# A chunked gated delta rule and an expert layer on one core: blockwise 16x16 inversion, ScalarE's x*sigmoid(x), and a new order of the work between heads

## The edit

The gating of q, k, v and z is one ScalarE instruction, Silu, in place of tanh on ScalarE and a product on VectorE; constants that held factors of 2 follow, and the expert layer does the same with its gates. The decays get a second buffer, and their loading, masking and exponentials come earlier. The inversion of the 16x16 blocks inverts all four 4x4 blocks of the diagonal at once, then merges them to 8x8 and to 16x16 with small products (`u01 = u00 @ n01 @ u11`). In the first step of the recurrence VectorE, not ScalarE, copies the solved values (vn). The order is new: the projections of q and k of head n+2 stand in steps 0 and 1 of the recurrence, those of z in steps 2 and 3, the v transposes of head n+1 ahead of the output, and the first two v projections of head n+2 within the output.

```diff
-QKJ, VJ, TR_QK, GRAM, TR_V, ZJ, JOBS_A = 0, 8, 12, 16, 28, 44, 24
+QKJ, VJ, TR_QK, GRAM, TR_V, ZJ, JOBS_A = 0, 12, 16, 20, 32, 52, 24
...
-CONV_STEPS, BASE_STEPS = 2 * 8, 2 * BLK - 4
+CONV_STEPS, BASE_STEPS = 2 * 8, 12
 
 GROUPS = (0, 2, 1, 3)
+Z_BANK = {0: 0, 2: 1, 1: 2, 3: 3}
...
+        if h == 1:
+            j += {QKJ: 4}.get(kind, 0)
+        if h == NK - 2:
+            j -= {ZJ: 4}.get(kind, 0)
         if h == NK - 1:
-            j -= {TR_V: 4, ZJ: 16}.get(kind, 0)
+            j -= {TR_V: 4, ZJ: 20}.get(kind, 0)
...
-        dec_ = sb("dec", [P, M, P])
-        dec = dec_[:]
+        dec2 = sb("dec2", [P, 2, M, P])
...
-                        drained_from_a(sp, h - 1, GRAM, g)
+                        drained_from_a(sp, h - 2, GRAM, g)
                 for r in range(R):
-                    sp.dma_start(dec.rearrange("p (u r) i -> p u r i", r=R)[:, :, r, :],
+                    sp.dma_start(dec2[:, h % 2].rearrange("p (u r) i -> p u r i", r=R)[:, :, r, :],
...
             def body(n, more, most):
                 if most:
+                    load_rows(n + 2)
...
                 scale_v(n)
+                if most:
+                    mask_rows(n + 2)
                 if more:
                     scale_decays(n + 1)
                     head_factors(n + 1)
                 gate(n, 0)
-                if most:
-                    mask_rows(n + 2)
                 out_rsqrt(n, 0)
...
             def z_by_token(h, g):
-                if g == 0:
+                i = Z_BANK[g]
+                if i == 0:
                     pe.wait_ge(s["wz_loaded"], (h + 1) * 16)
-                free_a(pe, h, ZJ, g)
+                free_a(pe, h, ZJ, i)
+                z_bank = ring_a[i]
...
-                    drained_from_b(pe, n, RJ["solve", u])
+                    if c:
+                        drained_from_b(pe, n, RJ["solve", u])
+                    else:
+                        pe.wait_ge(s["first_vn"], n * B + b + 1)
...
-                if more:
-                    proj(n + 1, 4)
-                    proj(n + 1, 5)
...
-                recur(n, 0, parity, z[0:2])
-                recur(n, 1, parity, z[2:4])
-                recur(n, 2, parity, qk[0:2])
-                recur(n, 3, parity, qk[2:3])
+                recur(n, 0, parity, qk[0:2])
+                recur(n, 1, parity, qk[2:4])
+                recur(n, 2, parity, (z[0], z[2]))
+                recur(n, 3, parity, (z[1], z[3]))
+                if more:
+                    by_token(n + 1, TR_V, 4)
                 gated_by_channel(n, 0)
                 output(n, 0)
-                for do in qk[3:4]:
-                    do()
+                if most:
+                    proj(n + 2, 4)
+                    proj(n + 2, 5)
                 gated_by_channel(n, 1)
                 output(n, 1)
-                if more:
-                    by_token(n + 1, TR_V, 4)
...
-            def half_tanh(h, j):
+            def silu(h, j):
 
                 drained_from_a(a, h, QKJ if j < 4 else VJ, j % 4)
-                a.wait_ge(s["act_done"], h * 8 + (j - 1 if j > 1 else 0) + 1)
-                a.activation(th[:, j % 2], y_of(h, j), ACT.Tanh, scale=0.5).then_inc(s["tanh_done"], 1)
-
-            def z_tanh(h, g, more):
-                filled_a(a, h, ZJ, g)
-                if g >= 2:
-                    drained_from_a(a, h, ZJ, g - 2)
-                else:
-                    a.wait_ge(s["act_done"], (h + (1 if more else 0)) * 8 + 9)
-                a.activation(th[:, g % 2], ring_a[g][:], ACT.Tanh, scale=0.5).then_inc(s["z_tanh"], 1)
+                a.activation(y_of(h, j), y_of(h, j), ACT.Silu).then_inc(s["act_done"], 1)
+
+            def z_silu(h, g):
+                i = Z_BANK[g]
+                filled_a(a, h, ZJ, i)
+                a.activation(gz[:, 4 * g:4 * g + 4].rearrange("p m d -> p (m d)"), ring_a[i][:], ACT.Silu
+                             ).then_inc(drained_a[i], 1)
...
                 merge64(n, 0)
                 merge64(n, 1)
-                recur(n, 0)
-                z_tanh(n, 0, more)
-                z_tanh(n, 1, more)
-                recur(n, 1)
-                z_tanh(n, 2, more)
-                z_tanh(n, 3, more)
-                recur(n, 2)
+                if most:
+                    decays(n + 2, 0)
+                    decays(n + 2, 1)
                 if most:
                     tap(n + 2, 0)
+                    tap(n + 2, 1)
+                recur(n, 1)
+                if most:
+                    tap(n + 2, 2)
+                    silu(n + 2, 0)
+                    tap(n + 2, 3)
+                recur(n, 2)
+                z_silu(n, 0)
+                if most:
+                    silu(n + 2, 1)
+                z_silu(n, 2)
+                if most:
+                    silu(n + 2, 2)
+                recur(n, 3)
+                if most:
+                    silu(n + 2, 3)
+                z_silu(n, 1)
+                z_silu(n, 3)
                 out_squares(n, 0)
                 out_squares(n, 1)
-                if most:
-                    tap(n + 2, 1)
-                recur(n, 3)
-                if most:
-                    tap(n + 2, 2)
+                if more:
+                    v_by_token(n + 1)
                 out_by_channel(n, 0)
                 out_squares(n, 2)
                 out_squares(n, 3)
                 if most:
-                    decays(n + 2, 0)
-                    tap(n + 2, 3)
-                    half_tanh(n + 2, 0)
+                    tap(n + 2, 4)
+                    tap(n + 2, 5)
                 out_by_channel(n, 1)
-                if most:
-                    half_tanh(n + 2, 1)
-                    decays(n + 2, 1)
-                if more:
-                    v_by_token(n + 1)
-                if most:
-                    half_tanh(n + 2, 2)
-                    half_tanh(n + 2, 3)
...
-            def silu(h, j):
-
-                d.wait_ge(s["tanh_done"], h * 8 + j + 1)
-                d.scalar_tensor_tensor(y_of(h, j), th[:, j % 2], 1.0, y_of(h, j), ALU.add, ALU.mult
-                                       ).then_inc(s["act_done"], 1)
-
-            def z_gate(h, g):
-
-                d.wait_ge(s["z_tanh"], h * 4 + g + 1)
-                d.scalar_tensor_tensor(gz[:, 4 * g:4 * g + 4].rearrange("p m d -> p (m d)"), th[:, g % 2], 1.0,
-                                       ring_a[g][:], ALU.add, ALU.mult).then_inc(drained_a[g], 1)
...
-            def invert_blocks(h, lo=1, hi=BLK):
-
-                ds = Steps(d, s["base_step"], h * BASE_STEPS + (2 * lo - 3 if lo > 1 else 0))
-                if lo == 1:
-                    d.wait_ge(s["raw_loaded"], (h + 1) * 16)
+            def diagonal_blocks(t, size, count, row=0, col=0):
+
+                return bass.AP(t[:].tensor, t[:].offset + row * BLK + col,
+                               ap=[list(t[:].ap[0]), [(BLK + 1) * (BLK // count), count], [BLK, size], [1, size]])
+
+            def invert_small(h, ds):
+
+                d.wait_ge(s["raw_loaded"], (h + 1) * 16)
+                n_, u_ = (diagonal_blocks(t, 4, 4) for t in (nblk, ublk))
+                ds.did(d.tensor_copy(u_[:, :, 0, 1:2], n_[:, :, 0, 1:2]))
+                for i in (2, 3):
+                    pv = prod[:, 0:4 * i * i].rearrange("p (b c j) -> p b c j", b=4, c=i)
+                    ds.wait()
+                    ds.did(d.tensor_tensor(pv, u_[:, :, 0:i, 0:i],
+                                           n_[:, :, 0:i, i].unsqueeze(2).to_broadcast([P, 4, i, i]), ALU.mult))
+                    ds.wait()
+                    ds.did(d.tensor_reduce(u_[:, :, 0:i, i], pv, AX.X, ALU.add))
+
+            def invert_merge(ds, size, second, last=None):
+
+                pairs = BLK // (2 * size)
+                u00 = diagonal_blocks(ublk, size, pairs)
+                u11 = diagonal_blocks(ublk, size, pairs, size, size)
+                u01 = diagonal_blocks(ublk, size, pairs, 0, size)
+                n01 = diagonal_blocks(nblk, size, pairs, 0, size)
+                x = xblk[:, 0:pairs * size * size].rearrange("p (b r c) -> p b r c", b=pairs, r=size)
+                pv = prod[:, 0:pairs * size ** 3].rearrange("p (b r c k) -> p b r c k", b=pairs, r=size, c=size)
+                left, right, dst = (u00, x, u01) if second else (n01, u11, x)
+                shape = [P, size, size, size]
+                ds.wait()
+                for b in range(pairs):
+                    t = d.tensor_tensor(pv[:, b], left[:, b].unsqueeze(2).to_broadcast(shape),
+                                        right[:, b].rearrange("p k c -> p c k").unsqueeze(1).to_broadcast(shape),
+                                        ALU.mult)
+                ds.did(t)
+                ds.wait()
+                for b in range(pairs):
+                    t = d.tensor_reduce(dst[:, b], pv[:, b], AX.X, ALU.add)
+                if last is None:
+                    ds.did(t)
                 else:
-                    ds.wait()
```

(138 more changed lines are left out.)

44 lines of the change are left out of this document (18 added, 26 removed).

## What the kernel has to compute

```
qkvz = layernorm(x) @ W_qkvz                      # per key head: q, k, 2 v, 2 z
q, k, v = silu(causal_conv4(q, k, v))             # silu(x) = x * sigmoid(x)
beta = sigmoid(b); g = cumsum over a chunk of -exp(A_log) * softplus(a + dt_bias)
N = -tril((k*beta) @ k.T * decay, -1)
T = inverse(I - N)                                # per chunk and value head
step over the chunks of a sequence:
    attn = q @ k.T * decay
    vn   = T @ (v*beta) - T @ (k*beta*exp(g)) @ state
    out  = (q*exp(g)) @ state + attn @ vn
    state = state*exp(g_last) + (k*exp(g_last - g)).T @ vn
y = rmsnorm(out * silu(z)) * norm_weight @ W_out
x = x + layernorm(y)
x = x + layernorm(sum over top 2 of 8 experts, w_down @ (silu(x@w_gate) * (x@w_up)), + a shared one)
```

## The kernel as it stood

| | before |
|---|---|
| time, median of 3 runs | 1530.76 us (1530.27 to 1533.31) |
| the profiled execution's own time | 1530.3 us |
| its span | 1528.6 us |
| PE busy | 1264.4 us (83%) |
| DVE (VectorE) busy | 1176.3 us (77%) |
| ACT (ScalarE) busy | 619.7 us (41%) |
| POOL (GpSimd) busy | 451.6 us (30%) |
| chain that ended last | PE 48%, DVE 40%, ACT 4%, POOL 3%, issue 3% |
| mean granted clock of TensorE | 0.879 of full speed |

### Profiler output for the unedited kernel

How to read it: one execution, slowest core, us unless ns; L and a number is a source line. 1 busy time by engine, 2 the same in 40 slices (tenths; PEclk the granted TensorE clock), 3 DMA queues, 4 the chain that set the end, 5 groups by cost and what they waited for, 6 DMA issues and landing times.

```text
span 1528.6 us, 30056 instructions
## 1 busy us (share of the span) xinstructions
PE 1264.4 (83%) x11768; PEld 943.3 (62%) x11768; DVE 1176.3 (77%) x2456; ACT 619.7 (41%) x1406; POOL 451.6 (30%) x344
## 2 busy tenths in 40 slices
PE   3648888897979798989888888888888988774995
PEld 2326666675757575757576766666666666663563
DVE  4676888788897979796979797978887888155556
ACT  1415544445354545453535353545444443230110
POOL 2122424233324233332424151424242422130000
PEclk8767989798989889897989897989898989695998
DMA  1121111111111111111121211111111110120110
GB/s 35 51 50 40 47 33 48 32 49 35 42 42 42 41 42 41 43 41 42 34 50 34 49 34 46 25 34 44 31 49 32 49 28 15 27 69 1 31 31 28
DMA packets 189676, 58.68 MB, mean 38 GB/s; under 512 B 124673, under 2 KB 189441, under 8 KB 189537
## 3 DMA queue, kind: packets, MB, share of 16 engines
q1 hardware_dynamic: 189536, 56.77, 15.7%
HBM read 45.06 MB, written 7.47 MB: 34 GB/s over the span
## 4 chain that ended last, share of the span: by engine, by line
PE 48%; DVE 40%; ACT 4%; POOL 3%; issue 3%; DMA 1%; POOLq 0%; DVEq 0%; ACTq 0%
DVE yv L1178 9%; DVE prod L1242 8%; PE bank L682 7%; PE bank L702 6%; PE bank L777 5%; PE bank L850 5%; DVE yqk L1188 4%; PE bank L657 4%; PE bank L716 4%; PE bank L733 4%; DVE yqk L1178 3%; DVE ublk L1245 3%; DVE ss_out L1329 2%; PE bank L744 2%; PE bank L654 2%
## 5 line engine op out<-in xcount | busy, mean ns | idle before, releaser
L522 POOL TENSOR_TENSOR Xm<-Xm,gz 128x512 f32<-128x512 f32 x64 | 85.9, 1352 | 313.9 <-DVE Xm L1304 309.0
L1178 DVE SCALAR_TENSOR_TENSOR yqk<-bank,convT,yqk 128x511 f32<-128x511 f32 (+2 forms) x192 | 140.7, 746 | 14.9 <-ACT yqk L898 10.4
L1178 DVE SCALAR_TENSOR_TENSOR yv<-bank,convT,yv 128x511 f32<-128x511 f32 (+2 forms) x192 | 140.7, 746 | 11.2 <-ACT yv L898 6.5
L777 PE MATMUL bank<-Wo,T 128*128 128x256 f32 x512 | 140.3, 435 | 7.6 <-ACT T L1012 6.1
L1242 DVE TENSOR_TENSOR prod<-ublk,nblk 128x4 f32<-128x4 f32 (+6 forms) x224 | 133.2, 595 | 6.2
L671 PE MATMUL bank<-xnT,Wqk 128*128 128x512 f32 x256 | 124.5, 614 | 13.1 <-DMA Wqk<-L_attn_W_qkvz_dram 7.6
L777 PEld LDWEIGHTS bank<-Wo,T 128*128 128x128 f32 x512 | 110.3, 221 | 31.9 <-issue 9.9
L671 PE MATMUL bank<-xnT,Wv 128*128 128x512 f32 x256 | 123.5, 616 | 0.3 <-DVE yqk L1178 0.2
L682 PE MATMUL bank<-Wz,xnT 128*128 128x256 f32 x512 | 122.0, 381 | 0.0
L1225 DVE TENSOR_TENSOR nmat<-bank,dec 128x256 f32<-128x256 f32 x128 | 48.1, 418 | 72.0 <-POOL dec L479 53.1
L682 PEld LDWEIGHTS bank<-Wz,xnT 128*128 128x128 f32 x512 | 95.6, 192 | 11.8
(11 more groups left out here) (177 smaller groups left out, 2671.2 us busy)
## 6 DMA issues: line engine op xcount, KB each, us to landing
dec<-decay_rows SPq DMA_DIRECT2D x32, 512.0 KB, 5.4
Wqk<-L_attn_W_qkvz_dram SPq DMA_DIRECT2D x16, 256.0 KB, 2.9
Wv<-L_attn_W_qkvz_dram SPq DMA_DIRECT2D x16, 256.0 KB, 6.1
Wz<-L_attn_W_qkvz_dram SPq DMA_DIRECT2D x16, 256.0 KB, 2.9
Wo<-L_attn_W_out_dram SPq DMA_DIRECT2D x16, 256.0 KB, 3.2
U<-U SPq DMA_DIRECT2D x64, 64.0 KB, 2.3
attn<-_attn_hidden_states_dram SPq DMA_DIRECT2D x2, 1024.0 KB, 5.6
raw_blocks<-nmat SPq DMA_DIRECT2D x128, 16.0 KB, 1.7
```

Of the source, the lines that this page charges most:

```text
L522: po.tensor_tensor(core[:, ms], core[:, ms], gz[:, ms], ALU.mult).then_inc(s["x_gated"], 1)
L777: mm = pe.matmul(ring_b[OUTJ[k] % 4][:, i * 256:(i + 1) * 256], xT[:, 4 * g + 2 * i + r], Wo[:, r], start=(r == 0), stop=(r == R - 1))
L1178: t = d.scalar_tensor_tensor(y_of(h, j)[:, back:], ring_a[j % 4][:, 0:S - back], tap_of(TAPS - 1 - back, h, j), y_of(h, j)[:, back:], ALU. ...
```

## Expected

TensorE bounds the kernel only inside the recurrence; around it VectorE's program order holds TensorE back. Gaining 6.3 us a head, 94 us over 15 heads, plus about 6 us elsewhere gives 1432 us (1392 to 1472, 8 times in 10).

## Timing with the edit

Run time went up by 2.8%.

The changed kernel takes 1573.72 us (median of 4 runs, 1569.55 to 1579.26) against 1530.51 us before in the same comparison (1527.76 to 1533.31): a ratio of 1.0284, 95% interval 1.0242 to 1.0327. It is slower by 43 us, where 98 us less had been forecast. The profile was taken of the slowest of these four runs (1579.26 us).

The account below looks back on a forecast made before the run.

Parts of the forecast that it names:

- 8 us a head gained around the merges: On the path: q/k gating 4.5 us, filters of v 4 and 5 (4.3 less 3.5 us), v gating 2.6 us.
- 1.5 us lost in the tail: Tail: first-half squares stand behind the last z on ScalarE, TensorE has only v transposes and scaling waits; gives back some 1.5 us.
- 6.3 us less: Net gain left per head in the head loop; 94 us over 15 heads.
- strongest way to the other side: Exponentials with table loads, and the inversion's block wait, each hold the recurrence 3 to 4 us; tail +3 us: about 1540 us.
- TensorE's work did not change: Head loop: TensorE's work is unchanged, so most of VectorE's saving is not time saved.
- The 31 table loads of the head loop: Exp and Silu alternate within each head; their table loads, 1283 ns for one, would mostly be in ScalarE's slack.
- about 6 us forecast for prologue and expert stage: Outside the head loop: about 6 us gained in the prologue and the expert stage.

Follow-up runs that it names:

- all four places put right: Changed kernel with inversion's first steps behind w_, first-half squares and sums early, accumulations ahead of v filters, Wz/Wo loads after the diagonal's copies: 1471.65 us, ratio 0.9614.
- the content alone: Kernel before with Silu on ScalarE and blockwise inversion in the old order, without VectorE's vn copy and the decays' second buffer: 1498.28 us, ratio 0.9777.

## Afterwards

### Why the prediction was wrong

**The main cause of the slowdown: waits of TensorE that the new order made. The dearest is the one for the scaled output, and it comes from ScalarE's place for the squares of the output's first half.** The change put z last in the recurrence, and on ScalarE the two squares of the first half, whose data had been ready for 6 us in the head looked at, behind the gating of the last z parts. ScalarE runs its program in order, so squares, sums, the power and the scaling began only when TensorE had made the last z, and TensorE waited 4.03 us a head for them (mean of the first 14 heads) and ran the next product in 5.30 us; in the head looked at, 5.51 us at a granted clock of 0.66. With these squares and their sums moved ahead (and one step of the inversion behind them), everything else as changed, the wait was 0.86 us, the product took 3.62 us and the kernel 1493.94 in place of 1573.72 us: 80 us, more than the whole slowdown of 43.

**Those 80 us are not the difference from the kernel before.** It has the same standstill ahead of the second half: 3.29 us of wait a head and 5.09 us for the product behind it. The new order took that one away and made one ahead of the first half, 1.0 us a head dearer. So against the kernel before the 3.6 us a head that were lost are spread: by TensorE's waits in the profiles, summed over the kernel, 13 us more for the scaled output (and 4 us more in the products behind it), 28 us more for w_, the right-hand side that VectorE makes for each chunk's product with the inverses, 29 us more for VectorE's accumulations of the output, and 21 us more "issue" waits at the small merges; shorter waits elsewhere give some 40 us back. Single edits show that the squares decide the sign (80 us), and that putting the others right brings less than their waits: 13 us for w_, 8 for the issue waits, nothing measurable for the accumulations.

**Two terms of the forecast failed, by about the same amount.** From first product with the inverses to the next head's, over 15 heads, a head takes 78.9 us before, 82.5 us changed, 77.1 us with the squares early and 75.2 us with all four places put right. The forecast had 8 us a head gained around the merges, 1.5 us lost in the tail and so 6.3 us less. Of the 9.9 us a head between this and the measured 3.6 us more, 3.9 are the tail's cost (5.4 us in place of 1.5), 1.9 are three places that stood in the sum at nothing, and the remaining 4.1 the gain (3.7 us in place of nearly 8).

**The tail's cost, "some 1.5 us" a head, measured 5.4 us.** The forecast named the place: the squares stand behind the last z, and TensorE has only the v transposes (1.9 us) to bridge the wait. It put too small a size on the chain behind them: squares and sums, 1.64 us for the power on GpSimd and 1.04 us for one scaling, 5.2 us in all from the first square to TensorE's next product; and it left out the clock that TensorE finds after such a wait, though the kernel before shows both in its own second half.

**Three smaller places cost about 1.9 us a head together.** (1) The inversion's first steps stand ahead of w_ of the second chunk and wait for blocks that land 7.8 us after their last product; TensorE's wait for w_ rose from 3.8 to 31.6 us. The forecast had this only as its strongest way to the other side, and so not in its sum, though the old order began the inversion 10.4 us into the head and the new one 5.6 to 7.1 us into it. With the steps moved behind w_ alone the kernel took 1560.23 us, 13 us less. (2) The small merges, whose groups of 128 short products and 128 weight loads take 1.2 us each, now follow the output directly, and the load of 512 KB of weights is issued at that moment; the issue waits rose from 4.0 to 24.6 us. With the load later, and nothing else, they were 14.5 us and the kernel took 1566.19 us, 8 us less, which is little more than the noise. (3) VectorE's accumulations of the output stand behind filters. With the accumulations alone moved ahead the kernel took 1572.54 us, no measurable gain: the wait for them ahead of the small merges stayed at 14.7 us, since the merges directly follow the output.

For (2), the Trainium skill, "Runtime: NRT & Kernel Launch", section "Instruction fetch mechanics", says that an engine's instructions are fetched by DMA in blocks of 16 KiB, and that this is mostly hidden. The page of the profile agrees on the size (95 packets, 1.56 MB on the instruction queue), but not on "hidden" at this place: in one head TensorE stopped from 274.6 to 278.0 us in the middle of the small merges, and a fetch ran from 275.7 to 276.7 us, as the load of the weights ended (276.0 us). That such a stop is the fetch is read from these times and not shown; the run with the later load supports it, and neither the 1.3 us from the end of the fetch to TensorE's next product nor the waits of over 2 us that stay in every fourth head with the later load were separated.

**The gain of 8 us a head was too large: it took VectorE's durations on the chain for time that ends with them.** The forecast counted 4.46 us of q/k gating, some 0.8 us of filters and 2.6 us of v gating, all around the merges. With the content alone, in the old order, VectorE's busy time in a head fell from 67.07 to 53.3 us and the head by 1.8 us only; from the first small merge to the next head's first product it took 26.9 us in place of 29.0, the mean of 14 heads. The reason is in the kernel before. ScalarE's last copy of the small merges and VectorE's transposes that need it (start us, us):

```profile
756.23 4.46 DVE L1188 SCALAR_TENSOR_TENSOR yqk<-th,yqk 128x512 f32<-128x512 f32 x2 [1.10 <-ACT th L905]
...
762.95 0.63 ACT L905 ACTIVATE th<-yv 128x512 f32<-128x512 f32 x1 [2.99 <-DVE yv L1178]
763.49 0.67 ACT L898 ACTIVATE yv<-bank,convT 128x512 f32<-128x512 f32 x1
764.06 0.37 ACT L950 ACTIVATE U<-bank 128x256 f32<-128x256 f32 x1
...
765.06 0.70 DVE L1260 STREAM_TRANSPOSE T<-U 96x512 f32<-96x512 f32 x1
```

VectorE came to the transposes at 765.06 us, and their input was ready at 764.43: directly, the gating and filtering ahead of them held the merges up for 0.6 us. In part VectorE had delayed that input too: TensorE's last small merge ended at 762.65 us, and ScalarE copied it 1.4 us later, behind a tanh that had waited for VectorE's filter. Together that is 2.0 us, about what the merges became shorter, and far from 8, since TensorE's own projections and merges took nearly as long. The chain of waits shows one of two near-equal paths.

**Right in the forecast.** TensorE's work did not change (1264.4 and 1264.7 us busy). The 31 table loads of the head loop did not make the kernel slower: the new content in the old order, with 33 of them, took 1498.28 us against 1532.33 before; what they cost by themselves no run separates. The way to the first head was shortened by 8.8 us (from 147.7 to 138.8 us), and the part behind the last head's start grew by 3.8 us: 5.0 us less together, against about 6 us forecast for prologue and expert stage.

### What to carry to other kernels

When work is put last in a stage, look at what stands behind it in the program of the engine that drains it: anything there whose data is ready earlier is held back with all that follows from it. Look for the same standstill in the kernel before, too: an order that takes it away in one half and makes it in the other gains nothing. Take a duration on the chain of waits as a gain only up to the point at which the next-longest path ends: look up when the other inputs of the next instruction were ready, and whether the same engine delayed those as well. A result that goes through memory needs its round trip (8 us here) between producer and first use, and no work that TensorE waits for should stand behind that first use in an engine's program.

### What was not expected of the hardware

- An idle time of 3.97 us of TensorE was paid for once more: the product behind it took 5.51 us at a granted clock of 0.66, and 3.62 us where the wait was 0.86 us. In the kernel before the waits of 3.3 us ahead of the second half were followed by products of 4.65 to 5.41 us in the first 14 heads, and with the content alone, where that wait was 1.9 us, by products of 3.72 us.
- VectorE's gating of two q/k tiles took 1.28 us for a pair at one place of the head before and 4.46 us for the other pair: 3.86 us for its first instruction, which ran while GpSimd scaled v for 3.60 us, and 0.68 us for the second. Part of what looked like VectorE work to be saved was this stretch; no run separates the cause.
- A table load delayed ScalarE by its own 1283 ns and no more:

```profile
721.42 1.78 ACT L979 ACTIVATE U<-bank 64x256 f32<-64x256 f32 x4 [4.39 <-PE bank L658]
723.21 1.28 ACT L950 ACT_TABLE_LOAD   x1
724.51 4.78 ACT L950 ACTIVATE dec<-dec,scal 128x128 f32<-128x128 f32 x16
```

The Trainium skill, "ScalarE: Activation LUTs", section "What ACT_TABLE_LOAD costs", gives 1283 ns and about 1380 ns more for a drain. The first figure agrees; the second is not seen here, as the load starts within 20 ns of the end of ScalarE's copies, and the exponentials within 20 ns of the end of the load.
